# A first sum moved behind the next unit, and the ones of the diagonal added in four instructions

## The chip, the core and the metric

The kernel runs on one core of a Trainium2 chip. The metric is the device time of one execution in microseconds, as the median of several runs. Before the change it is 2434.0 us (three runs, 2433.99 to 2434.66).

TensorE is called PE here, VectorE DVE, ScalarE ACT, GpSimd POOL and SyncE SP, as in the profile.

## The reference, cut to what matters

Four graph layers follow each other on 3125 nodes and 103,125 edges, each followed by a residual sum and a layer norm. Every layer gathers rows of the nodes at the sources of the edges and sums them at their targets. The third one does it for three relations:

```python
src = jnp.concatenate([edge_index[0], self_idx])
dst = jnp.concatenate([edge_index[1], self_idx])
for r in range(N_REL):
    score = jax.nn.leaky_relu(a_s[src] + a_d[dst], NEG_SLOPE)
    mask = jnp.concatenate([edge_type == r, jnp.ones((N,), dtype=bool)])
    score = jnp.where(mask[:, None], score, NEG)
    ...
    rel_out = jax.ops.segment_sum(msg, dst, num_segments=N)
```

What an edge adds depends on its source, its target and its relation alone. So edges with the same three can be counted, and the layers then work with dense matrices of counts. Each layer adds one loop per node, for every relation in the third layer: that is a one on the diagonal of each matrix of counts.

## The kernel before, in words

A first stretch sorts the edges into blocks by their target. `count_edges` then makes the counts, and the layers read them back from memory. The change lies in `count_edges` alone, which takes from about 62 to 392 us of the execution.

**Blocks and units.** There are 25 blocks of 125 nodes. A loop of 25 bodies runs on all five engines, one body per block i. The counts of a block are a tile `stage[slot]`, 125 partitions by 3 relations, 25 blocks and 128 columns, float16, with three slots. A body is cut into 11 units. For a unit, DVE writes one-hot matrices (`lo_room` at L489, `col_room` at L493, six chunks of a pair of instructions, chunk c for units 2c and 2c+1; the sixth chunk is a third as long). PE multiplies them into two of six PSUM banks (L576, six matmuls; the last unit has three), and ACT moves the banks into `stage` (L637). Unit 10 alone is moved by DVE (a CAST at L479), and that only in the next body, behind chunk 0 of that next block: the queue of DVE has CAST, chunks 1 to 5, then chunk 0 of the next block, then the next CAST, which waits for unit 10 of PE.

**Sums.** The counts over all relations are a tile `total` with two slots. PE adds the three relations of a part of `stage` through an identity matrix into banks 6 and 7 (L547), and ACT moves that to `total` (L629). There are four such sums in a body, and the table `SUMS` says behind which unit each stands: the first two belong to the block before (parts 2 and 3 of its columns), the last two to this block (parts 0 and 1). A sum on PE waits until ACT has moved the sum before it (`moved`), since they share the banks 6 and 7. This text calls them sums 0 to 3, and the moves of ACT T0 to T3.

**Diagonal and stores.** When T1 of body i+1 is through, block i is complete, and POOL (loop at L461) adds the identity to its own square of `stage`, all three relations in one instruction (L466, 125 partitions by 375 elements), and to that of `total` (L469, 125 by 125). Both count the semaphore `diag` up. SP waits for both (L656), and for the landing of all earlier stores, and then issues four stores of 800 KB: one for each relation (L660) and one for the total (L662).

**Slots.** ACT may write `total` again only when the block that last used the slot has landed: at T2 of body i it waits for the stores of block i-2 (L626, semaphore `stored`).

The order on each engine is written out by hand; there is no planner.

Of the kernel before, what the change touches and what calls it, by code (L numbers as in the profile page):

```python
# [16 lines left out]
ALU = mybir.AluOpType  # L17
# [4 lines left out]
P = 125  # L22
# [7 lines left out]
R = 3  # L30
# [12 lines left out]
STAGES = 3  # L43
# [364 lines left out]
def count_edges(nc, K, S):  # L408
# [12 lines left out]
    by_act = [n for n in range(UNITS) if n not in BY_DVE]  # L421
    acts = lambda n: sum(i <= n for i in by_act)

    SUMS = {0: (2, True), 3: (3, True), 6: (0, False), 9: (1, False)}
    BY_ACT = len(by_act)

    with ExitStack() as ctx:
# [5 lines left out]
        stage, total = K.stage, K.total  # L433
# [24 lines left out]
        with nc.Block() as block:  # L458
            @block.gpsimd
            def _(pool):  # L460
                with pool.Fori(0, NB) as i:  # L461

                    pool.wait_ge(moved, 4 * i + 7)

                    own = stage[0:P, bass.ds(i % STAGES, 1), :, bass.ds(i, 1), 0:P].rearrange("p a r h d -> p (a r h) d")
                    pool.tensor_tensor(own, own, K.ident16[0:P, 0:P].unsqueeze(1).to_broadcast([P, R, P]), ALU.add  # L466
                                       ).then_inc(diag, 1)
                    own = total[0:P, bass.ds(i % 2, 1), bass.ds(i, 1), 0:P].rearrange("p a h d -> p (a h) d")
                    pool.tensor_tensor(own, own, K.ident16[0:P, 0:P].unsqueeze(1), ALU.add).then_inc(diag, 1)  # L469
                pool.wait_ge(Q.mx, 2)  # L470
                pool.partition_all_reduce(Q.gmax[:, 1], Q.gmax[:, 0], P, bass.bass_isa.ReduceOp.max).then_inc(Q.mxr, 1)

# [55 lines left out]
            def _(pe):  # L528
# [4 lines left out]
                def add_up(i, n, c, before):  # L533

                    done = i - 1 if before else i
                    if before:
                        pe.wait_ge(taken_a, BY_ACT * i + (acts(8) if c == 2 else BY_ACT))
                        if c == 3:
                            pe.wait_ge(taken_v, i + 1)
                    else:  # L540
                        pe.wait_ge(taken_a, BY_ACT * i + BY_ACT + acts(3 * c + 2))
                    slot = (i + STAGES - 1) % STAGES if before else i % STAGES

                    pe.wait_ge(moved, 4 * i + n + 1)
                    for part in range(2 if c < 3 else 1):
                        for r in range(R):
                            ins = pe.matmul(K.ps[0:P, 6 + part, 0:BANKW], K.ident16[0:P, 0:P],  # L547
                                            stage[0:P, bass.ds(slot, 1), r, :, 36 * c + 18 * part:36 * c + 18 * part + 18]
                                            .rearrange("p a h d -> p (a h) d"), start=(r == 0), stop=(r == R - 1))
                    ins.then_inc(summed, 1)  # L550
# [18 lines left out]
                with pe.If(wide < 1):  # L569
                    with pe.Fori(0, NB) as i:  # L570
                        for n in range(UNITS):
# [7 lines left out]
                            ins.then_inc(counted, 1)  # L579
                            if n in SUMS:  # L580
                                add_up(i, list(SUMS).index(n), *SUMS[n])
                with pe.Else():
                    pe.sem_inc(wide_used, 1)
                    with pe.Fori(0, NB) as i:
                        for n in range(UNITS):
# [15 lines left out]
                            ins.then_inc(counted, 1)  # L601
                            if n in SUMS:
                                add_up(i, list(SUMS).index(n), *SUMS[n])

# [14 lines left out]
            def _(act):  # L619
                act.sem_inc(taken_a, BY_ACT)  # L620

                def move_total(i, n, c, before):
                    act.wait_ge(summed, 4 * i + n + 1)
                    if n == 2:

                        act.wait_ge(stored, 64 * i + 64 * (STAGES - 1))  # L626
                    slot = bass.ds((i + 1) % 2 if before else i % 2, 1)
                    out, got = total_move(slot, c)
                    act.activation(out, got, ACT.Copy).then_inc(moved, 1)  # L629

                with act.Fori(0, NB) as i:
                    act.wait_ge(stored, 64 * i + 64)
                    for n in range(UNITS):
                        if n in by_act:
                            act.wait_ge(counted, UNITS * i + UNITS + n + 1)
                            out, got = unit_move(bass.ds(i % STAGES, 1), n)
                            act.activation(out, got, ACT.Copy).then_inc(taken_a, 1)  # L637
                        if n in SUMS:
                            move_total(i, list(SUMS).index(n), *SUMS[n])
                move_total(NB, 0, 2, True)  # L640
# [11 lines left out]
            @block.sync  # L652
            def _(sp):
                sp.sem_inc(stored, 64 * STAGES)
                with sp.Fori(0, NB) as i:
                    sp.wait_ge(diag, 2 * i + 2)  # L656

                    sp.wait_ge(stored, 64 * i + 64 * STAGES)
                    for r in range(R):
                        sp.dma_start(K.counts[r, :, bass.ds(i, 1)].rearrange("p a h d -> p (a h d)"),  # L660
                                     stage[:, bass.ds(i % STAGES, 1), r].rearrange("p a h d -> p (a h d)")).then_inc(stored, 16)
                    sp.dma_start(K.counts_all[:, bass.ds(i, 1)].rearrange("p a h d -> p (a h d)"),  # L662
                                 total[:, bass.ds(i % 2, 1)].rearrange("p a h d -> p (a h d)")).then_inc(stored, 16)
# [1491 lines left out]
def build(nc, args, out):  # L2155
# [5 lines left out]
    with ExitStack() as ctx:  # L2161
# [26 lines left out]
        with nc.cleanup_on_exit():  # L2188
            c0 = ExitStack()
            held = lambda name, shape, dt: c0.enter_context(nc.sbuf_tensor(name, shape, dt, side="right"))  # L2190
            K.stage = held("stage", [ROWS, STAGES, R, NB, PAD], F16)
            K.total = held("total", [ROWS, 2, NB, PAD], F16)
            K.hx = held("hx0", [P, NB, D + 8], F32)
            with ExitStack() as c2:
                sb2 = lambda name, shape, dt: c2.enter_context(nc.sbuf_tensor(name, shape, dt))
                K.keys = sb2("keys", [P, NCH, 2], F32)
                K.group_base = sb2("group_base", [P, SPAN], F32)
                K.iota_col = sb2("iota_col", [P, BANKW], F16)
                K.iota_pair = sb2("iota_pair", [P, GW, 2], F16)
                K.window_lo = sb2("window_lo", [P, SPAN], F16)  # L2200
                K.window_col = sb2("window_col", [P, SPAN], F16)
                K.wide = sb2("wide", [1, 1], I32)
                prepare(nc, K)
                K.lo_room = held("lo_room", [P, PITCH * PAD], BF16)
                K.col_room = held("col_room", [P, PITCH * GW], BF16)
                K.first = Scores(held, lambda n: None, 1, D + 2, K.hx, 3, room=K.col_room)
                count_edges(nc, K)

            layer_one(nc, K, "g0", 0, K.counts_all, col("b0", 0), degree=True, early=True)
            c0.close()  # L2210
# [89 lines left out]
```

## Time and profile before

The profiled execution took 2434.16 us; its span, from the first to the last instruction, is 2432.2 us.

| engine | busy us | share of the span |
|---|---|---|
| PE | 1994.4 | 82% |
| DVE | 1931.5 | 79% |
| ACT | 1692.9 | 70% |
| POOL | 185.2 | 8% |

The shares are means over stretches with different limits, and `count_edges` is one stretch of some 330 us. The page's chain that ended last covers only the last instructions of the kernel, so a stretch in the middle is read from the waits and the timeline of that stretch. Times of a row are counted from the start of the span.

### The profile page before, as it was taken

How to read it: one execution, taken by the hardware profiler on the slowest of the kernel's cores; microseconds unless marked ns; L12 is line 12 of the kernel's file. 1: busy time of each engine (PE TensorE's matmuls, PEld its weight loads, DVE VectorE, ACT ScalarE, POOL GpSimd, SP SyncE). 2: the span in 40 equal slices, each digit the busy share in tenths (PEclk: the TensorE clock that was granted, in tenths of full speed). 3: DMA queues.
4: the chain of work that ended last, by engine and by line, in shares of the span. 5: the costliest groups of instructions: out<-in, count | busy, mean ns of one | idle time of the engine just before them, and what ended most of it. 6: DMA issues, size and time to landing. Idle time of an engine off the chain costs nothing. (4 is left out here: it accounts for less than half of the span.)

```text
span 2432.2 us, 84872 instructions
## 1 busy us (share of the span) xinstructions
PE 1994.4 (82%) x34484; PEld 1809.0 (74%) x34484; DVE 1931.5 (79%) x3432; ACT 1692.9 (70%) x2494; POOL 185.2 (8%) x116
## 2 busy tenths in 40 slices
PE   5788885997997996789668999889998899969745
PEld 5555554996997996668658999689996899959723
DVE  7788885887887887333489999899998999966854
ACT  6799995666666665020079999799997999837622
POOL 3133330000000000000010000000000000002500
PEclk9899997998998998899889999999999999989968
DMA  5266666442442440637333332233322333125201
GB/s 123 112 266 269 269 269 238 129 135 68 132 129 78 125 134 14 217 121 229 109 98 98 105 93 84 68 96 97 105 72 77 92 93 105 31 95 163 81 0 27
DMA packets 179031, 294.75 MB, mean 121 GB/s; under 512 B 6022, under 2 KB 158778, under 8 KB 178750
## 3 DMA queue, kind: packets, MB, share of 16 engines
q1 hardware_dynamic: 178138, 289.07, 36.2%
q8 instruction: 221, 3.62, 0.7%
q0 software_dynamic: 624, 1.66, 0.2%
q14 instruction: 48, 0.39, 0.1%
HBM read 206.04 MB, written 84.47 MB: 119 GB/s over the span
## 5 line engine op out<-in xcount | busy, mean ns | idle before, releaser
L1400 ACT ACTIVATE relmsk<-relad,relthr 125x625 bf16 (+1 forms) x1080 | 770.9, 809 | 19.2 <-DVE relsel L1457 18.6
L1607 PE MATMUL ps<-relmv,relsel 125*128 125x66 f16 x15000 | 735.2, 196 | 33.1 <-DVE relsel L1457 30.9
L1607 PEld LDWEIGHTS ps<-relmv,relsel 125*128 125x128 f16 x15000 | 683.4, 100 | 50.4 <-DVE relsel L1457 31.9
L1611 PE MATMUL ps<-relmv,relct 125*128 125x132 f16 x3750 | 543.9, 229 | 4.3 <-issue 4.3
L1457 DVE TENSOR_TENSOR relsel<-relmsk,relct 125x1920 f16<-125x1920 bf16 (+1 forms) x375 | 422.5, 1127 | 12.4 <-ACT relmsk L1400 12.4
L1452 DVE SCALAR_TENSOR_TENSOR relsel<-relad,relthr,relct 125x625 f16<-125x625 f16 (+1 forms) x420 | 357.9, 861 | 7.8 <-DVE relnum L1486 5.5
L1611 PEld LDWEIGHTS ps<-relmv,relct 125*128 125x128 f16 x3750 | 246.4, 99 | 5.0 <-issue 5.0
L637 ACT ACTIVATE stage<-ps 125x900 f32 x250 | 215.7, 949 | 7.3 <-PE ps L576 7.2
L576 PE MATMUL ps<-col_room,lo_room 125*128 125x150 bf16 x1575 | 143.4, 233 | 36.5 <-ACT stage L637 28.9
L576 PEld LDWEIGHTS ps<-col_room,lo_room 125*128 125x128 bf16 x1575 | 111.8, 98 | 76.2 <-ACT stage L637 60.9
L1728 PE MATMUL ps<-parts,ct 125*128 125x128 f16 x2500 | 150.5, 222 | 15.4 <-issue 12.7
L1728 PEld LDWEIGHTS ps<-parts,ct 125*128 125x128 f16 x2500 | 143.4, 99 | 22.6 <-issue 13.0
L547 PE MATMUL ps<-stage,ident 125*125 (+1 forms) x534 | 128.7, 374 | 33.4 <-ACT total L629 26.5
L1287 PE MATMUL ps<-g1mv,g1sel 125*128 125x130 f16 x2500 | 148.7, 220 | 3.5 <-DVE g1sel L1154 3.5
L1287 PE MATMUL ps<-mv,stage 125*128 125x130 f16 x2500 | 149.2, 220 | 2.9 <-DVE stage L1154 2.9
L1287 PE MATMUL ps<-g2mv,g2sel 125*128 125x130 f16 x2500 | 148.8, 220 | 3.1 <-DVE g2sel L1154 3.1
L1287 PEld LDWEIGHTS ps<-g1mv,g1sel 125*128 125x128 f16 x2500 | 145.6, 97 | 5.4 <-DVE g1sel L1154 3.1
L1287 PEld LDWEIGHTS ps<-g2mv,g2sel 125*128 125x128 f16 x2500 | 145.8, 97 | 5.1 <-DVE g2sel L1154 3.1
L1287 PEld LDWEIGHTS ps<-mv,stage 125*128 125x128 f16 x2500 | 145.8, 97 | 4.4 <-DVE stage L1154 3.7
L493 DVE TENSOR_TENSOR col_room<-iota_pair,window_col 125x1800 bf16<-125x1800 f16 x150 | 148.2, 988 | 0.0
L489 DVE TENSOR_TENSOR lo_room<-iota_pair,window_lo 125x1536 bf16<-125x1536 f16 x150 | 129.9, 866 | 2.6 <-PE ps L530 2.6
L1774 DVE TENSOR_SCALAR z<-ps,dinv,span 125x128 f32 x50 | 16.8, 403 | 133.1 <-PE ps L1728 133.1
(498 smaller groups left out, 2848.3 us busy)
## 6 DMA issues: line engine op xcount, KB each, us to landing
counts<-stage SPq DMA_DIRECT2D x75, 800.0 KB, 4.8
ct<-counts_all SPq DMA_DIRECT2D x75, 800.0 KB, 4.7
relct<-counts SPq DMA_DIRECT2D x75, 800.0 KB, 5.0
counts_all<-total SPq DMA_DIRECT2D x25, 800.0 KB, 7.1
stage<-counts_all SPq DMA_DIRECT2D x25, 800.0 KB, 4.7
g1ct<-counts_all SPq DMA_DIRECT2D x25, 800.0 KB, 4.7
g2ct<-counts_all SPq DMA_DIRECT2D x25, 800.0 KB, 4.6
relad<-ad_rows SPq DMA_DIRECT2D x12, 1250.0 KB
```

The costliest lines, as they stand in the source:

```text
L489: v.tensor_tensor(lo1[:, p0:p1], K.iota_pair[:, 0:PAD].unsqueeze(1).to_broadcast(shape), window_lo[:, bass.ds(i * (PITCH // 2) + p0, p1 - ...
L493: v.tensor_tensor(col1[:, p0:p1], K.iota_pair[:].unsqueeze(1).to_broadcast(shape), window_col[:, bass.ds(i * (PITCH // 2) + p0, p1 - p0)]. ...
L547: ins = pe.matmul(K.ps[0:P, 6 + part, 0:BANKW], K.ident16[0:P, 0:P], stage[0:P, bass.ds(slot, 1), r, :, 36 * c + 18 * part:36 * c + 18 * p ...
L576: ins = pe.matmul(target(n, j, 128), lo1[:, g // 2, 0:128, g % 2], col1[:, g // 2, :, g % 2].rearrange("p (x d) -> p x d", d=2), start=Tru ...
L637: act.activation(out, got, ACT.Copy).then_inc(taken_a, 1)
L1287: ins = pe.matmul(K.ps[:, b, a * F:(a + 1) * F], sel[:, s % 5, a, b], Q.mv[:, s, (2 * p + a) * F:(2 * p + a + 1) * F], start=False, stop=F ...
L1400: act.activation(msk[:, s % 5, n, :, 0:P], ad[:, bass.ds(g % 2, 1), h] .rearrange("p a (b d) -> p (a b) d", d=PAD)[:, :, 0:P], ACT.Relu, b ...
L1452: v.scalar_tensor_tensor(sel[:, s % 5, h, :, 0:P], ad[:, bass.ds(g % 2, 1), h].rearrange("p a (b d) -> p (a b) d", d=PAD)[:, :, 0:P], Q.th ...
L1457: v.tensor_tensor(sel[:, s % 5, H - n:H], msk[:, s % 5, 0:n], c.unsqueeze(1).to_broadcast([P, n, 5, PAD]), ALU.min).then_inc(w.masked, 1)
L1607: pe.matmul(K.ps[:, b, 2 * h * F:2 * (h + 1) * F], sel[:, s % 5, h, b], vs[:, (h * 2 + p) * 2 * F:(h * 2 + p + 1) * 2 * F], start=False, s ...
L1611: ins = pe.matmul(K.ps[:, b, 0:2 * HF].rearrange("p (h a f) -> p h a f", h=H, a=2)[:, :, 1], ct[0:P, s // 5, b, s % 5], vs[:, (4 + p) * HF ...
L1728: ins = pe.matmul(K.ps[:, b, 0:D], ct[0:P, s // 5, b, s % 5], parts[:, s, p], start=(s == 0 and p == 0), stop=(s == NB - 1 and p == 1))
```

## The change

The table `SUMS` puts sum 0 behind unit 1 instead of unit 0, on PE and on ACT at once. POOL adds the ones in four instructions of 125 by 125, one for each relation and one for the total, each counting `diag` up by one, and SP waits for four per block instead of two.

```diff
-    SUMS = {0: (2, True), 3: (3, True), 6: (0, False), 9: (1, False)}
+    SUMS = {1: (2, True), 3: (3, True), 6: (0, False), 9: (1, False)}
...
-                    own = stage[0:P, bass.ds(i % STAGES, 1), :, bass.ds(i, 1), 0:P].rearrange("p a r h d -> p (a r h) d")
-                    pool.tensor_tensor(own, own, K.ident16[0:P, 0:P].unsqueeze(1).to_broadcast([P, R, P]), ALU.add
-                                       ).then_inc(diag, 1)
-                    own = total[0:P, bass.ds(i % 2, 1), bass.ds(i, 1), 0:P].rearrange("p a h d -> p (a h) d")
-                    pool.tensor_tensor(own, own, K.ident16[0:P, 0:P].unsqueeze(1), ALU.add).then_inc(diag, 1)
+                    for own in [stage[0:P, bass.ds(i % STAGES, 1), r, bass.ds(i, 1), 0:P] for r in range(R)] + \
+                            [total[0:P, bass.ds(i % 2, 1), bass.ds(i, 1), 0:P]]:
+                        own = own.rearrange("p a h d -> p (a h) d")
+                        pool.tensor_tensor(own, own, K.ident16[0:P, 0:P].unsqueeze(1), ALU.add).then_inc(diag, 1)
...
-                    sp.wait_ge(diag, 2 * i + 2)
+                    sp.wait_ge(diag, 4 * i + 4)
```

One line goes, so that lines behind it have a number less by one in the changed kernel.

The start of a body on ACT, before: the rows at L637 are moves of units out of `ps`, the row at L629 is T0, and the ISA rows carry the waits.

```order
L637 ISA [waits count_counted]
L637 ACTIVATE stage<-ps 125x2x75x6
L623 ISA
L629 ISA [waits count_summed]
L629 ACTIVATE total<-ps 125x2x25x18
L635 REGISTER_ALU
L637 ISA [waits count_counted]
L637 ACTIVATE stage<-ps 125x2x75x6
```

The same place with the change (L636 are the units, L628 is T0):

```order
L636 ISA [waits count_counted]
L636 ACTIVATE stage<-ps 125x2x75x6
L634 REGISTER_ALU
L636 ISA [waits count_counted]
L636 ACTIVATE stage<-ps 125x2x75x6
L622 ISA
L628 ISA [waits count_summed]
L628 ACTIVATE total<-ps 125x2x25x18
```

The move of unit 1 now stands ahead of T0, so that T0, with its wait for the sum, has two moves of units ahead of it in the body. PE has its matmuls in the same order: units 0 and 1, then the six matmuls of sum 0.

The loop of POOL before: the ISA rows set registers, the first of them also waits for `moved`.

```order
L466 ISA [waits count_moved]
L466 ISA
L466 TENSOR_TENSOR stage<-stage,ident 125x3x125
L469 ISA
L469 TENSOR_TENSOR total<-total,ident 125x125
```

And with the change:

```order
L468 ISA [waits count_moved]
L468 ISA
L468 TENSOR_TENSOR stage<-stage,ident 125x125
L468 ISA
L468 TENSOR_TENSOR stage<-stage,ident 125x125
L468 ISA
L468 TENSOR_TENSOR stage<-stage,ident 125x125
L468 ISA
L468 TENSOR_TENSOR total<-total,ident 125x125
```

One instruction over three squares has become three over one square each, with a row that sets registers ahead of each; the wait stands ahead of the first alone, as before.

## Rows read from the trace of the kernel before

**Rows 1.** Waits from 0 to 720 us: who waited for whom; total us, times, longest.

```profile
POOL stage L466 <- ACT total L629: 227.0, 25, 31.4
...
ACT total L629 <- DMA counts_all<-total: 6.8, 12, 4.8
```

**Rows 2.** Timeline, two bodies: start us, duration us, engine, line, count, idle before.

```profile
231.26 0.63 DVE L479 CAST stage<-ps 125x450 f32 x1 [1.68 <-PE ps L576]
...
240.89 1.09 DVE L493 TENSOR_TENSOR col_room<-iota_pair,window_col 125x1800 bf16<-125x1800 f16 x1
...
243.46 2.04 SPq L660 DMA_DIRECT2D counts<-stage  x3
...
253.04 0.92 ACT L629 ACTIVATE total<-ps 125x900 f32 x1 [0.18 <-DMA counts_all<-total]
...
255.89 0.63 DVE L479 CAST stage<-ps 125x450 f32 x1 [1.67 <-PE ps L576]
```

**Rows 3.** Timeline, one body: DVE, ACT, PE and POOL around T0 and T1.

```profile
243.51 0.63 DVE L479 CAST stage<-ps 125x450 f32 x1 [1.53 <-PE ps L576]
...
244.07 0.59 PE L576 MATMUL ps<-col_room,lo_room 125*128 125x150 bf16 x6 [0.79 <-ACT stage L637]
...
244.84 0.93 ACT L637 ACTIVATE stage<-ps 125x900 f32 x1
...
245.04 1.36 PE L547 MATMUL ps<-stage,ident 125*125 x6 [0.38 <-ACT total L629]
...
246.60 0.92 ACT L629 ACTIVATE total<-ps 125x900 f32 x1 [0.83 <-PE ps L547]
...
247.43 2.55 ACT L637 ACTIVATE stage<-ps 125x900 f32 x3
...
249.67 0.95 DVE L489 TENSOR_TENSOR lo_room<-iota_pair,window_lo 125x1536 bf16<-125x1536 f16 x1
249.83 0.57 ACT L629 ACTIVATE total<-ps 125x450 f32 x1
...
250.54 1.09 DVE L493 TENSOR_TENSOR col_room<-iota_pair,window_col 125x1800 bf16<-125x1800 f16 x1
...
250.78 4.20 POOL L466 TENSOR_TENSOR stage<-stage,ident 125x375 f16 x1 [7.66 <-ACT total L629]
...
253.13 1.08 DVE L493 TENSOR_TENSOR col_room<-iota_pair,window_col 125x1800 bf16<-125x1800 f16 x1
...
254.94 0.42 POOL L469 TENSOR_TENSOR total<-total,ident 125x125 f16 x1
```

**Rows 4.** Timeline of the first blocks: adds of POOL beside DVE, and the first stall.

```profile
91.80 1.25 POOL L466 TENSOR_TENSOR stage<-stage,ident 125x375 f16 x1 [31.36 <-ACT total L629]
92.22 1.65 DVE L489 TENSOR_TENSOR lo_room<-iota_pair,window_lo 125x1536 bf16<-125x1536 f16 x1
...
93.02 1.13 POOL L469 TENSOR_TENSOR total<-total,ident 125x125 f16 x1
...
93.79 1.31 DVE L493 TENSOR_TENSOR col_room<-iota_pair,window_col 125x1800 bf16<-125x1800 f16 x1
...
103.96 0.92 ACT L629 ACTIVATE total<-ps 125x900 f32 x1 [4.80 <-DMA counts_all<-total]
...
108.13 0.62 DVE L479 CAST stage<-ps 125x450 f32 x1 [5.77 <-PE ps L576]
...
115.61 3.99 POOL L466 TENSOR_TENSOR stage<-stage,ident 125x375 f16 x1 [15.77 <-ACT total L629]
116.17 0.42 DVE L489 TENSOR_TENSOR lo_room<-iota_pair,window_lo 125x512 bf16<-125x512 f16 x1
```

**Rows 5.** Timeline of the end of counting: the last CAST, the last adds.

```profile
378.83 0.62 DVE L479 CAST stage<-ps 125x450 f16<-125x450 f32 x1 [3.38 <-PE ps L576]
...
390.97 0.90 POOL L466 TENSOR_TENSOR stage<-stage,ident 125x375 f16 x1 [14.37 <-ACT total L629]
...
391.82 0.42 POOL L469 TENSOR_TENSOR total<-total,ident 125x125 f16 x1
```

## The prediction, as it was put on record

> **What bounds the kernel now.** I read first the waits of the counting stretch, then the timeline of single bodies. Two waits stand out [rows 1]: POOL waits 227.0 us for T1, which costs nothing in itself, and ACT waits at T2 for stores of the total 12 times in 25 bodies. That is small in sum (6.8 us, of which 4.8 is one early stall), but it is the mark of a closed ring. Follow one block through two bodies [rows 2]. The CAST starts at 231.26. DVE then runs without a gap to the end of chunk 0's second instruction at 240.89 + 1.09 = 241.98: 10.72 us. SP issues the stores at 243.46: 1.48 us for the two adds and SP's start. ACT's T2 begins at 253.04, after a wait for the store of the total: 9.58 us. The CAST of that body starts at 255.89: 2.85 us. Sum: 10.72 + 1.48 + 9.58 + 2.85 = 24.63, and that is exactly 255.89 - 231.26, two bodies. Two bodies cannot be shorter than this chain.
>
> Why DVE stands in it: the add of POOL that starts at 250.78 takes 4.20 us, although the same instruction took 0.90 where DVE did nothing of the kind [rows 3, 5]. It ends at 254.98, 0.77 behind the end of DVE's last instruction at 253.13 + 1.08 = 254.21. So in the steady bodies POOL gets nowhere until DVE pauses.
>
> From the CAST at 108.13 to that at 378.83 [rows 4, 5] there are 22 bodies of 12.305 us, or 11 rings of 24.6.
>
> **Part 1, sum 0 behind unit 1.** Now ACT waits 0.83 for sum 0, behind one unit [rows 3]. PE could not start the sum before T3 had been moved: it idled 0.38 and more between unit 0 (244.07 + 0.59) and 245.04. Unit 1 takes 0.59 at most and mostly fits into that gap, so the sum still begins near 245.04, and T0 stays near 246.60. But ACT has moved unit 1 (0.80, a third of 249.83 - 247.43) by then. T1 comes 0.80 earlier: 249.03 instead of 249.83, or 5.52 instead of 6.32 behind the CAST at 243.51. Taken alone, a body of ACT would be about 11.3: ten units at 0.80, three moves at 0.83 (246.60 to 247.43), the half one at 0.42, and some 0.4 of waits that stay. But T0 and T1 are in no term of the ring: DVE's run, the adds, the stores and the way from T2 to the CAST hold none of it. ACT comes to T2 about a microsecond sooner and waits there for the store. Worth in the ring: nothing, as long as POOL waits for DVE's pause. If that cover goes, up to 12.305 - 11.3 = 1.0 us a body.
>
> **Part 2, four adds.** If they begin in DVE's pause, their length is a term. Two adds ended at 254.94 + 0.42 = 255.36, 1.15 behind the pause's start [rows 3]. For 125 elements there are three prices: 0.28 from the end of the DVE instruction that held it up (94.15 - 93.87, [rows 4]), 0.37 from the end of one add to the end of the next where nothing disturbs (392.24 - 391.87, [rows 5]), and 0.42 as the whole row. Four adds are then 1.12 at the least, 1.68 at the most; I take 0.28 + 3 x 0.37 = 1.39, since the later adds stand behind another add as in rows 5. Against 1.15 that is +0.24 a ring (-0.03 to +0.53). SP's wait asks for all four, as it did for both, so no store starts earlier.
>
> The Trainium skill (GPSIMD Engine Reference, Performance versus the Vector engine) puts a two-input add at about 2.6 cycles an element, which would make 4 x 125 as long as 375 + 125 and the ring unchanged, a time of 2435.2. The rows disagree: 125 elements take 0.42 and 375 take 0.90 [rows 5], not a third.
>
> The start: block 0's adds ran between DVE instructions (91.80 to 94.15, [rows 4]). Two more adds have two more DVE instructions of about 1.0 to wait for, 2.0 later, and bodies 0 and 1 come some 1.2 earlier by part 1, so the first stall, which ends at 103.96 with the landing of block 0, ends about 0.8 later (0 to 2). The end: the last adds run undisturbed with nothing beside them, 0.42 + 3 x 0.37 = 1.53 instead of 1.27: +0.26.
>
> **Sum.** 2434.16 (the profiled execution, 0.16 above the median) + 11 x 0.24 + 0.8 + 0.26 = **2437.9**. With the bounds of the adds (-0.3 to +5.8) and of the start: 2434 to 2442.
>
> **Rivals.**
>
> *A, the adds run between DVE's instructions (faster).* Twice POOL did get in while DVE was busy: in block 0, both adds ended right behind one DVE instruction, and the next one of DVE was stretched instead [rows 4]. The moment may decide. At 91.80 the add started 0.42 ahead of DVE's next instruction and won; at 115.61 it started 0.56 ahead (116.17) and lost, for 3.99 us; in the steady bodies it starts 0.24 into the row of 250.54, far ahead of the next, and loses [rows 3, 4]. With T1 0.80 earlier POOL starts at 249.98, in the row of 249.67, 0.56 ahead of 250.54. That is the losing number, but by 0.14 alone, and on a different pair of instructions; early and late blocks could also differ in something else. If the adds win, they end behind four DVE instructions from 250.6 on, before chunk 0. Each stretches DVE by 0.22 (1.31 against 1.09), a body of DVE is 10.72 + 4 x 0.22 = 11.60, and the ring falls below twice that. Then part 1 counts too, and DVE bounds: 22 x (12.305 - 11.60) = 15.5 less, with start and end about 2419.7.
>
> The Trainium skill (SBUF — State Buffer, Who interferes with whom) says that a DVE instruction with two SBUF inputs contends with a GpSimd instruction that reads SBUF, and that whichever comes first has the shared ports for a whole instruction while the other blocks. Read strictly, POOL would wait for one DVE instruction and then go: case A, 2419.7. The steady rows speak against it: POOL waited from 250.78, and the DVE instruction of 253.13 still went ahead of it [rows 3]. The rows of block 0 agree with it.
>
> *B, the fourth add is left out of the pause (slower).* Part 1 makes the first free body, behind the stall, about 11.3 long. DVE's pause is then 11.3 - 10.72 = 0.6, plus 0.63 of the CAST, which is no add of two SBUF tiles: 1.2 against 1.39 for four adds. If POOL loses the ports between its adds, the add of the total waits for the next pause, some 11 us later, once; the stall that follows makes the later pauses wide. That is about 10 us more, 2448. It decides when the pause is shorter than the four adds and DVE goes ahead of a waiting add. For it: the steady rows. Against: an add that stands behind another got in at 94.15.
>
> *C, the 4.20 us are the price of the broadcast form, not of DVE.* Then four plain adds are done at once, ACT bounds at 11.3, and the time is about 2434 - 22 x 1.0 = 2412. The 0.90 of the same form in rows 5 speaks against it.
>
> **Chances.** The forecast's case 0.53, A 0.28, B 0.10, C 0.03, anything else 0.06. A measurement of this kernel can tell 0.2%, here 4.9 us, from no change. The forecast's own range is 2434 to 2442; its upper part lies past 2438.9, so I count 0.38 of its 0.53 as the same and 0.15 as slower. Faster is A and C, 0.31. Slower is 0.15, B and a part of the rest: 0.28. Same: 0.41. The range reaches down to A, since that is more than 2 in 10, and leaves B and C out: 2418 to 2442.
>
> **What the changed profile would show.** Right: ACT's wait of 0.83 at T0 is down to about 0.2; T1 stands 5.5 behind the CAST; POOL's first add starts 6.5 behind the CAST and lasts about 4.4, to the pause; four adds end 1.4 behind DVE's last instruction; T2 waits a microsecond or more for the store in most bodies; two bodies take 24.9. Wrong: POOL's first add lasts under 1.5 us in the steady bodies and DVE rows of 1.3 appear beside it (A), or one body shows an add of some 11 us (B).

## The result, and the profile after

The changed kernel takes 2441.99 us (median of 14 runs, 2436.22 to 2443.99) against 2434.19 before (14 runs, 2432.83 to 2438.72). The ratio is 1.0028, with a 95% interval of 1.0020 to 1.0035: slower by 7.8 us, 4.9 to 8.5 by the interval. The forecast was 2437.9, slower by 3.7 to 3.9. The sum had the direction and the place of the loss; about half of its size was not foreseen.

The profiled execution took 2442.53 us, its span 2440.3. Its waits from 0 to 720 us (who waited for whom; total us, times, longest) answer to [rows 1]:

```profile
POOL stage L468 <- ACT total L628: 215.0, 24, 30.4
...
ACT total L628 <- DMA counts_all<-total: 27.5, 14, 7.1
```

ACT's wait at T2 for the store of the total has gone from 6.8 to 27.5 us: T1 and the units come earlier, and ACT waits at the store instead. The timeline of two late bodies answers to [rows 2, 3] (start us, duration us, engine, line, count, idle before):

```profile
297.30 0.63 DVE L478 CAST stage<-ps 125x450 f32 x1 [0.90 <-PE ps L575]
...
302.83 0.56 ACT L628 ACTIVATE total<-ps 125x450 f32 x1
...
303.78 5.28 POOL L468 TENSOR_TENSOR stage<-stage,ident 125x125 f16 x3 [5.95 <-ACT total L628]
...
306.92 1.09 DVE L492 TENSOR_TENSOR col_room<-iota_pair,window_col 125x1800 bf16<-125x1800 f16 x1
...
307.71 0.92 ACT L628 ACTIVATE total<-ps 125x900 f32 x1 [1.86 <-DMA counts_all<-total]
...
309.01 0.42 POOL L468 TENSOR_TENSOR total<-total,ident 125x125 f16 x1
...
309.78 2.03 SPq L659 DMA_DIRECT2D counts<-stage  x3
...
310.56 0.63 DVE L478 CAST stage<-ps 125x450 f32 x1 [2.55 <-PE ps L575]
...
319.35 0.93 ACT L628 ACTIVATE total<-ps 125x900 f32 x1 [0.25 <-DMA counts_all<-total]
...
322.20 0.63 DVE L478 CAST stage<-ps 125x450 f32 x1 [0.93 <-PE ps L575]
```

Walk the ring as before. DVE's last instruction ends at 306.92 + 1.09 = 308.01, 10.71 behind the CAST. The four adds end at 309.43, 1.42 later (1.15 before). SP issues at 309.78, T2 of the next body begins at 319.35, 9.57 later, and the CAST follows at 322.20, 2.85 later. The two bodies take 24.90 instead of 24.63. They are no longer alike: 13.26 and 11.64. The ring ties a body to the one after the next, so it fixes the sum of two bodies and leaves their split free. In the long one T2 waits 1.86, in the short one 0.25.

The first blocks and the end of counting answer to [rows 4, 5]:

```profile
91.66 3.18 POOL L468 TENSOR_TENSOR stage<-stage,ident 125x125 f16 x3 [30.42 <-ACT total L628]
...
94.80 1.13 POOL L468 TENSOR_TENSOR total<-total,ident 125x125 f16 x1
...
109.89 0.63 DVE L478 CAST stage<-ps 125x450 f32 x1 [7.63 <-PE ps L575]
...
385.38 0.63 DVE L478 CAST stage<-ps 125x450 f16<-125x450 f32 x1 [4.16 <-PE ps L575]
...
398.56 1.18 POOL L468 TENSOR_TENSOR stage<-stage,ident 125x125 f16 x3 [15.92 <-ACT total L628]
...
399.69 0.42 POOL L468 TENSOR_TENSOR total<-total,ident 125x125 f16 x1
```

The CAST behind the first stall stands at 109.89 instead of 108.13, and the last one at 385.38 instead of 378.83. The 22 bodies between them, taken as 11 rings, are now 25.04 a ring (275.49 / 11) instead of 24.61: 4.8 us. The four adds of the end take 1.55 instead of 1.27.

Ring and late bodies do not give the same figure: 24.90 against a mean of 25.04. Other bodies are longer. In five of them the way from T2 to the next CAST takes 3.24 to 3.94 instead of 2.85. Two stretches of windows show one of these and then the undisturbed body from above (from:to, length us; busy of PE, PEld, DVE, ACT, POOL; granted TensorE clock; DMA share; GB/s):

```profile
131.90:135.90 4.00, 2.90 (x13) 2.10 (x14) 0.56 (x2) 3.86 (x5) 1.95 (x4) 0.67 0.25 101
...
307.70:310.60 2.90, 1.56 (x9) 1.05 (x9) 0.35 (x2) 2.89 (x4) 1.73 (x4) 1.00 0.00 0
```

The granted clock was 0.67 in the first and 1.00 in the second. Of the two levels, 1.2 and 2.4 GHz, that is the lower one for two thirds of the first stretch. The timeline shows the same at sum 3 behind T2, the first row from a body with the long way (169.4:173.4 had a granted clock of 0.68), the second from the undisturbed one:

```profile
170.49 2.23 PE L546 MATMUL ps<-stage,ident 125*125 x6 [2.15 <-ACT total L628]
...
308.77 1.36 PE L546 MATMUL ps<-stage,ident 125*125 x6 [2.11 <-ACT total L628]
```

The same six matmuls take 2.23 instead of 1.36. In the trace of before, three stretches of the same place (240.6:243.6, 253:256, 265:268.2) had 1.00. PE idled some 2.1 us ahead of both rows above, so such an idle does not always lower the clock; but in each of the five bodies that lost time PE had idled 1.93 to 2.24 us at this place.

### The profile page after: what moved, and what is told of

It is laid out like the page before. It is cut to its first block and busy times, and to the rows that moved or that the text cites. A ratio compares the mean times of both kernels' runs of the same rounds, so it can differ in the third digit from the quotient of the medians.

```text
span 2440.3 us, 84972 instructions
## 1 busy us (share of the span) xinstructions
PE 1984.1 (81%) x34484; PEld 1809.2 (74%) x34484; DVE 1936.9 (79%) x3432; ACT 1693.6 (69%) x2494; POOL 203.2 (8%) x166
## 5 line engine op out<-in xcount | busy, mean ns | idle before, releaser
L1456 DVE TENSOR_TENSOR relsel<-relmsk,relct 125x1920 f16<-125x1920 bf16 (+1 forms) x375 | 417.0, 1112 | 11.7 <-ACT relmsk L1399 11.7
L1451 DVE SCALAR_TENSOR_TENSOR relsel<-relad,relthr,relct 125x625 f16<-125x625 f16 (+1 forms) x420 | 365.4, 879 | 8.3 <-DVE relnum L1485 6.9
L636 ACT ACTIVATE stage<-ps 125x900 f32 x250 | 215.9, 945 | 9.1 <-PE ps L575 8.9
L575 PEld LDWEIGHTS ps<-col_room,lo_room 125*128 125x128 bf16 x1575 | 116.8, 100 | 66.7 <-ACT stage L636 38.4
L546 PEld LDWEIGHTS ps<-stage,ident 125*125 125x125 f16 x534 | 71.9, 141 | 79.4 <-issue 61.7
```

What stands on the lines that cost most here:

```text
L575: ins = pe.matmul(target(n, j, 128), lo1[:, g // 2, 0:128, g % 2], col1[:, g // 2, :, g % 2].rearrange("p (x d) -> p x d", d=2), start=Tru ...
L1451: v.scalar_tensor_tensor(sel[:, s % 5, h, :, 0:P], ad[:, bass.ds(g % 2, 1), h].rearrange("p a (b d) -> p (a b) d", d=PAD)[:, :, 0:P], Q.th ...
L1456: v.tensor_tensor(sel[:, s % 5, H - n:H], msk[:, s % 5, 0:n], c.unsqueeze(1).to_broadcast([P, n, 5, PAD]), ALU.min).then_inc(w.masked, 1)
```

## The experiments

The theory was the ring: the two parts act on different terms, the adds on the ring, the sum on nothing that counts. The rivals were that the earlier T1 lets POOL in between DVE's instructions (A), that the move itself costs something, and that the price lies in the form of the adds (C).

**The move alone.** Before, with the table alone changed:

```diff
-    SUMS = {0: (2, True), 3: (3, True), 6: (0, False), 9: (1, False)}
+    SUMS = {1: (2, True), 3: (3, True), 6: (0, False), 9: (1, False)}
```

> Only sum 0 goes behind unit 1; POOL keeps its two adds. Theory of the ring (DVE's run of 10.7, the adds behind it, the stores, T2 to the CAST; two bodies cannot be shorter): the move stands outside the ring, two bodies stay 24.6, T2 waits about a microsecond longer for the store, and the time is that of before plus what TensorE's clock loses in longer waits at T2, 0 to +4 us. Rival M (the move itself is the loss of 7.8 us): +6 to +9 us. Rival G (ACT bounds, the move gains): -10 us or more.

Measured: 2423.69 us, median of 12 runs; ratio 0.9976 (0.9958 to 0.9994). The median tells little here, since the times fall into two groups: seven from 2420.4 to 2423.8 and five from 2432.5 to 2439.5. The profiled execution is one of the seven. One of its bodies:

```profile
248.85 0.63 DVE L479 CAST stage<-ps 125x450 f32 x1
...
253.90 0.56 ACT L629 ACTIVATE total<-ps 125x450 f32 x1
...
254.83 1.02 POOL L466 TENSOR_TENSOR stage<-stage,ident 125x375 f16 x1 [9.65 <-ACT total L629]
255.02 1.65 DVE L489 TENSOR_TENSOR lo_room<-iota_pair,window_lo 125x1536 bf16<-125x1536 f16 x1
...
255.82 1.13 POOL L469 TENSOR_TENSOR total<-total,ident 125x125 f16 x1
256.59 1.31 DVE L493 TENSOR_TENSOR col_room<-iota_pair,window_col 125x1800 bf16<-125x1800 f16 x1
...
260.62 0.63 DVE L479 CAST stage<-ps 125x450 f32 x1
```

This is rival A with two adds. POOL starts 0.19 ahead of DVE's next instruction, gets in, and DVE's two next ones are stretched (1.65 for 0.95, 1.31 for 1.08). A body is 11.77, the CASTs of the steady bodies wait 0.14 us at most, and T2 waits for a store only in the first stall. The theory's "worth nothing" is wrong for these runs; the rival that the move costs something is wrong for them as well.

**The move alone, twice more**, one run each with a profile, to see the other group:

> Sum 0 behind unit 1 alone, unaltered, for a second trace; its times fell in two groups, near 2422 and near 2436. In the first group POOL's add starts 0.18 us ahead of a DVE instruction and gets in, body 11.77. If a trace of the second group comes, the theory expects POOL's add to start about 6.47 us behind the CAST, to wait for DVE's pause, and two bodies of 24.6 or a little more. Rival (another cause of the two groups): the same add pattern in both.

> Sum 0 behind unit 1 alone, as in the run before it, once more for a third trace, since an execution can fall into either of the two groups: the same is expected of both theories.

Measured: 2433.26 and 2438.74 us, beside 2435.66 for before (7 runs). Two bodies of the first:

```profile
292.91 0.63 DVE L479 CAST stage<-ps 125x450 f32 x1 [0.92 <-PE ps L576]
...
299.36 5.01 POOL L466 TENSOR_TENSOR stage<-stage,ident 125x375 f16 x1 [6.23 <-ACT total L629]
303.04 0.92 ACT L629 ACTIVATE total<-ps 125x900 f32 x1 [1.60 <-DMA counts_all<-total]
...
305.89 0.63 DVE L479 CAST stage<-ps 125x450 f32 x1 [2.27 <-PE ps L576]
...
317.53 0.63 DVE L479 CAST stage<-ps 125x450 f32 x1 [0.92 <-PE ps L576]
...
327.60:331.50 3.90, 2.78 (x13) 1.91 (x14) 0.64 (x1) 3.83 (x5) 1.78 (x2) 0.69 0.26 105
```

Here POOL starts 6.45 behind the CAST, not 5.98, waits 5.0 us for DVE's pause, and the two bodies take 24.62: the ring of before, unchanged by the move, split 12.98 and 11.64. So the same program has two patterns, and each tends to keep itself up. Where POOL gets in, the CAST is late against ACT, T1 stands 5.05 behind it, and the next add starts early enough again. Where POOL waits, the CAST is early, T1 stands 5.52 behind it, and the next add comes too late again. The hold is not perfect. In the trace of the first group POOL got in in all 22 steady bodies. In this one it got in once, at 337.62. The next add started at 349.26, 0.18 ahead of DVE's next instruction as in the first group, and still waited 5.49 us.

The last line is a stretch behind T2 with a granted clock of 0.69; this body's CAST, at 331.51, came 3.85 behind T2. The other trace of this group (2438.74 us) has the same at the CASTs of 181.54 and 280.51: 3.45 and 3.44 from T2 instead of 2.85, with a granted clock of 0.77 in 178.1:181.5 and in 277.1:280.5. From its CAST at 107.20 to the one at 379.20 the 22 bodies take 272.00 us, against 270.70 before, and these two make 1.2 of the 1.3. POOL does two adds there, so the clock loss comes with the move, not with the four adds.

**The adds alone.** The changed kernel with the old table:

```diff
-    SUMS = {1: (2, True), 3: (3, True), 6: (0, False), 9: (1, False)}
+    SUMS = {0: (2, True), 3: (3, True), 6: (0, False), 9: (1, False)}
```

> Only the diagonal is split into four adds; sum 0 stays behind unit 0. Ring: the four adds end 1.4 instead of 1.15 us behind DVE's last instruction, 11 rings by 0.25 to 0.3 are +2.7 to +3.3, the last adds +0.3, the first stall +0 to +2: +3 to +5 us together, and bodies that stay nearly equal in length, with T2 waiting less than with the move, so no loss of clock. Rival S (the four adds are the whole loss): +7 to +9 us. Rival M: 0 to +1 us.

Measured: 2441.41 us (7 runs); ratio 1.0027 (1.0016 to 1.0038), so +7.2 us, 3.9 to 9.2. That is more than the theory's +3 to +5, and it lies in the band of rival S, by which the adds are the whole loss. Two bodies:

```profile
259.60 0.63 DVE L478 CAST stage<-ps 125x450 f32 x1 [2.04 <-PE ps L575]
...
266.87 4.49 POOL L468 TENSOR_TENSOR stage<-stage,ident 125x125 f16 x3 [7.89 <-ACT total L628]
...
271.32 0.42 POOL L468 TENSOR_TENSOR total<-total,ident 125x125 f16 x1
...
281.65 0.92 ACT L628 ACTIVATE total<-ps 125x900 f32 x1 [0.56 <-DMA counts_all<-total]
...
284.51 0.63 DVE L478 CAST stage<-ps 125x450 f32 x1 [2.04 <-PE ps L575]
```

Plain squares of 125 wait as long as the broadcast form did, so C falls. The adds end at 271.74, two bodies are 24.91, and T2 to the CAST is 2.86; in no steady body is it over 2.94, and PE idles 1.5 us at most ahead of that sum. Over the whole stretch a ring is 24.885 (+0.27, 3.0 in eleven); the first stall is 1.84 longer; the end 0.27. These are 5.1 us of the 7.2. In this trace most of the rest lies behind the counting, in code that is the same. From the last add to the end the traces here take 3.2 us less to 4.0 more than the one of before, so the rest is not assigned to a cause.

**The changed kernel once more**, for its clock:

> The changed kernel unaltered, for a second trace. If TensorE's clock takes part in the loss, the bodies with more than 2.9 us from T2 to the next CAST are again those with a lower granted clock in that stretch, and all others have 2.85. If something else stretches that way (the add of POOL, the CAST behind DVE), such bodies have the full clock.

Measured: 2441.9 us. In three steady bodies the way from T2 to the CAST was over 3: 3.71, 3.16 and 3.09; in the others it was 2.93 at most. Windows of the first of them and of a body without:

```profile
182.10:185.90 3.80, 2.69 (x12) 1.77 (x13) 0.26 (x2) 3.75 (x5) 1.64 (x4) 0.71 0.26 108
...
207.90:210.80 2.90, 1.56 (x9) 1.05 (x9) 0.21 (x2) 2.90 (x4) 1.55 (x4) 1.00 0.09 35
```

The others had 0.83 and 0.86; three stretches of bodies without the long way (207.9:210.8, 257.9:260.9, 332.9:335.8) had 1.00. Way and clock go together in this trace as in the other one.

**The ones added by DVE.** The changed kernel, but DVE adds the ones in two instructions between chunks 4 and 5 of the next body, and POOL only those of the last block. Two clears on ACT are added for slots that are read before they are written; SP's count starts higher to match.

```diff
+                def ones_before(i):
+                    v.wait_ge(moved, 4 * i + 3)
...
+                    v.tensor_tensor(own, own, K.ident16[0:P, 0:P].unsqueeze(1).to_broadcast([P, R, P]), ALU.add
+                                    ).then_inc(diag, 2)
...
+                            if c == 4:
+                                ones_before(i)
```

> The changed order with sum 0 behind unit 1, and DVE adds the ones itself, in two instructions between chunks 4 and 5 of the next body (POOL only those of the last block). Ring: the adds no longer wait for DVE's pause and end about 8.7 us behind the CAST instead of 12.1; the ring falls to about 21, under two bodies of ACT (11.3) and DVE (10.7 + 0.45 = 11.2), so a body is 11.3 to 11.5 and the time 18 to 22 us less than before. Rival (the loss lies in the stores or in the sums themselves, POOL's adds are beside the path): within 4 us of before.

And the same with sum 0 behind unit 0:

> As the run with the ones added by DVE, but sum 0 behind unit 0 as before. Ring: with the ring gone ACT bounds with its wait of 0.83 at T0, a body is 12.2 to 12.25, and the time is 1 to 3 us less than before; the difference to the run with sum 0 behind unit 1 is then what the move is worth without the ring, some 0.8 us a body, 17 to 20 us. Rival (DVE or POOL bounded both): both runs alike.

Measured: 2405.52 us (4 runs; ratio 0.9885, 0.9871 to 0.9900) and 2423.36 (5 runs; 0.9958, 0.9945 to 0.9971). A body of the first:

```profile
246.70 0.62 DVE L485 CAST stage<-ps 125x450 f32 x1 [0.16 <-PE ps L585]
...
252.24 0.56 ACT L638 ACTIVATE total<-ps 125x450 f32 x1
...
254.74 0.35 DVE L476 TENSOR_TENSOR stage<-stage,ident 125x375 f16 x1
...
255.01 0.22 DVE L479 TENSOR_TENSOR total<-total,ident 125x125 f16 x1
255.08 0.99 ACT L638 ACTIVATE total<-ps 125x900 f32 x1
...
255.57 2.03 SPq L669 DMA_DIRECT2D counts<-stage  x3
...
257.99 0.63 DVE L485 CAST stage<-ps 125x450 f32 x1 [0.18 <-PE ps L585]
```

And of the second:

```profile
247.17 0.63 DVE L485 CAST stage<-ps 125x450 f32 x1 [0.97 <-PE ps L585]
...
250.27 0.93 ACT L638 ACTIVATE total<-ps 125x900 f32 x1 [0.84 <-PE ps L556]
...
259.26 0.63 DVE L485 CAST stage<-ps 125x450 f32 x1 [0.97 <-PE ps L585]
```

SP issues 8.87 behind the CAST instead of 12.48, T2 waits for no store, and a body is 11.29 with the sum behind unit 1 and 12.09 with it behind unit 0. ACT's wait of 0.84 at T0 and DVE's 0.97 at the CAST stand in the second alone. So the move is worth 17.8 us (2423.36 - 2405.52) once the ring is out of the way: some 0.8 in each of 22 bodies, the 0.80 by which part 1 had T1 earlier, and 11.29 is the body of about 11.3 that it had worked out for ACT. Both gained more than expected, since the first stall went too: the CAST of [rows 4] at 108.13 stands at 100.03 in the first. That is the best version here, 28.7 us ahead of before and 36.5 ahead of the changed kernel.

**The total stored first.** The changed kernel, POOL untouched; SP issues the store of the total ahead of the three others, under a semaphore of its own, and T2 waits for that alone:

```diff
-                        act.wait_ge(stored, 64 * i + 64 * (STAGES - 1))
+                        act.wait_ge(total_stored, 16 * i + 16)
...
+                    sp.dma_start(K.counts_all[:, bass.ds(i, 1)].rearrange("p a h d -> p (a h d)"),
+                                 total[:, bass.ds(i % 2, 1)].rearrange("p a h d -> p (a h d)")).then_inc(total_stored, 16)
```

> The changed kernel, POOL with its four adds as it is, but SP stores the total first and ACT waits at T2 for that store alone (a semaphore of its own); the three relations follow. Ring: three of four stores leave the ring, about 5 of its 24.9 us, and two bodies could be about 20; then ACT or DVE bound, a body is 11.3 where POOL's adds wait for the pause and 11.6 to 11.8 where they run between DVE's instructions: 14 to 22 us less than before. Rival (POOL's wait for DVE is what costs, whoever waits for the store): the time of the changed kernel, 5 to 9 us more than before.

Measured: 2410.97 us (4 runs), beside 2435.66 for before; ratio 0.9901 (0.9884 to 0.9917). The gain of 24.7 is above the 14 to 22 expected; the first stall shrank here too, and the CAST of [rows 4] at 108.13 stands at 102.21.

```profile
207.43 0.63 DVE L478 CAST stage<-ps 125x450 f32 x1 [0.52 <-PE ps L575]
...
213.90 5.51 POOL L468 TENSOR_TENSOR stage<-stage,ident 125x125 f16 x3 [5.57 <-ACT total L628]
216.03 0.93 ACT L628 ACTIVATE total<-ps 125x900 f32 x1
218.88 0.63 DVE L478 CAST stage<-ps 125x450 f32 x1 [0.51 <-PE ps L575]
...
219.37 0.42 POOL L468 TENSOR_TENSOR total<-total,ident 125x125 f16 x1
220.14 0.34 SPq L659 DMA_DIRECT2D counts_all<-total  x1
```

POOL waits as ever, and its last add even runs beside the next CAST. But in the steady bodies T2 waits for no store, and a body is 11.45. What bounded was the closed ring, not POOL's wait in itself: it can be opened at the store as well as at the adds.

## Why the prediction was right, and where it was wrong

**What bounds.** Shown. The ring from DVE's run over adds, SP, stores and T2 to the CAST after the next gave 24.63 for two bodies before, 24.90 after, 24.62 with the move alone where POOL waits, and it was gone in the three versions that opened it, two with the ones added by DVE and one with the total stored first.

**Part 1.** T1 stands 5.53 behind the CAST, where 5.52 was worked out, and T0 no longer waits. Its price of nothing holds as long as POOL waits for the pause, and the 0.8 a body that it would bring came when the ring was opened. Two things were missed. First, the earlier T1 makes the bodies uneven. The prediction had T2 wait a microsecond or more in most bodies; late in the stretch it does so in every second one (1.86 against 0.25), and in some of these the wait is followed by a lower granted clock. The bodies at 121.71, 158.62, 196.07, 247.00 and 322.20 all lie on the path that ends at 385.38, and lose 1.09 + 1.04 + 0.93 + 0.42 + 0.39 = 3.9 us there. The prediction put this at nothing: its way from T2 to the CAST stayed at 2.85. Second, the earlier T1 can let POOL in, below.

**Part 2.** The length of four adds in the pause came out as 1.42 for 1.39, and a ring as +0.27 for +0.24: 3.0 us in eleven rings instead of 2.64, as the adds alone have it. The end cost +0.28 for +0.26. The start came out near its size by luck. Between the CASTs of 65.90 and 109.89 lie 43.99 us, against 43.03 before: +0.96, near the +0.8 of the forecast, but both pieces are smaller than put. Four adds that each wait for one DVE instruction made the stalled body 1.83 longer instead of 2.0, as the adds alone show too (1.84), and part 1 gave back 0.9 instead of 1.2. A further 0.8 of the late CAST at 109.89 is there at the first CAST of counting already (65.90 for 65.10); the other traces have that one between 0.5 earlier and 1.3 later, and the changed kernel both times late, so it is not assigned.

**The sum.** The trace has 4.8 in the 22 steady bodies where 2.64 stood. The path through them is not eleven rings but ten, and two bodies of 11.54, at 135.87 and 173.32, in which POOL did get in and DVE bounds. The long ways from T2, put down to the clock, make 3.9 and the adds 2.5 in ten rings; the two bodies take 23.08 instead of a ring of 24.61, 1.5 less. With start and end that is 6.0 us, or 6.8 with the 0.8 at the start of counting, of the 8.4 between the two profiled executions (2442.53 - 2434.16). Another 1.0 is that the last adds begin 13.18 behind the last CAST instead of 12.14, which other traces have between 10.03 and 12.45; the rest is within what later stretches scatter. The chances put slower at 0.28, behind no change at 0.41 and even faster at 0.31, because +3.7 was less than a measurement can tell; with the clock in the sum slower would likely have come first. The median lies inside the range, which ends at 2442, by 0.01 us, and that end stood for longer adds and a longer stall, not for what came: that is luck. The missing term is the clock. That it goes with the long bodies is shown in four traces; that it causes them is argued from rows, as no run here held the clock up to see the time come back. By the medians the adds alone make 7.2, and the move alone, in the five slower of its twelve runs (median 2436.08), 1.9. Together that is 9.1 for a loss of 7.8, so how much the clock makes in the median of the runs stays open.

**Rival A.** The number that was called the losing one, 0.56 ahead of DVE's next instruction, lost in every late body where it stood, and the forecast chose rightly. What it did not see is that the same move with two adds has a second pattern, in which they start 0.19 ahead and win. By their times seven of the twelve runs belong to it, of which one was profiled. It gave some 11 us (2420.4 to 2423.8, where A had 2419.7). The four adds break this pattern: at 141.90 in the changed kernel, where POOL got in, the four ended 1.3 later behind the CAST than two did in the move alone, and in the next body the first add started 0.02 ahead of DVE's next instruction and lost. The same happened at 179.39 and 191.01. So the split adds probably have a second price, the gain that the move would have had in part of the runs.

Over all traces with adds on POOL, a first add that started 0.06 to 0.49 us ahead of a full-size `lo_room` instruction, within the `col_room` one before it, got in 36 of 37 times; one that started 0.02 or less ahead of it lost all four times, and one that started within a `lo_room` instruction got in 8 of 107 times. Why the start decides is open, and the one miss of the 37 (at 349.26, above) shows that it does not decide alone. The Trainium skill (SBUF — State Buffer, Who interferes with whom) calls the shared pair of ports an exclusive lock, and says that issue order, not the shape, decides who blocks. The stretched DVE rows agree (1.65 for 0.95 behind an add). An add that waits 5.01 us while five DVE instructions pass it does not follow from that rule as the prediction read it, one instruction and then the other, and here the measurement decides.

**Rivals B and C.** Both fell. In B the fourth add was to be left behind for 11 us. In the bodies at 147.41, 184.86 and 210.65 the pause was too short for four, and the last two adds simply went on beside the next CAST, 0.12 to 0.92 behind its start. What they held up was DVE's next instruction, by some 0.2 us. C fell with the adds alone.

## What to carry to other kernels

Where a store's landing frees a buffer, follow one block through as many bodies as there are slots: what stands in that ring counts with its full length once a lap, and a gain anywhere else shows only when the ring is opened. An instruction that waits for a pause of another engine costs what is behind it in the pause, so splitting it is paid for by the fixed part of each piece; look first whether the other engine can do it in its own order, or whether the transfer that is waited for can go first. And a kernel whose times fall into two groups has to be profiled more than once before its mechanism is named.

## What the runs showed of the hardware

- DVE does the add of the ones in 0.35 us for 125 by 375 and 0.22 for 125 by 125, where POOL takes 0.90 and 0.42 undisturbed, and up to 5.49 for the larger one beside DVE (349.26, the move alone, second trace).
- A POOL add of two SBUF tiles can be passed by five DVE instructions in a row, or go behind the first; which of the two mostly went with a start that differs by half a microsecond (0.57 ahead of DVE's next instruction at 299.36, 0.19 at 254.83).
- Adds of POOL that follow each other closely keep their turn between DVE's instructions (91.66 to 95.93), each one's wait being one DVE instruction.
- Idle times of PE of some 2 us, once in two bodies, were followed by a granted clock of 0.67 to 0.86 in some bodies and of 1.00 in others, with two adds on POOL as with four; where it fell, the six matmuls of a sum took up to 2.23 us instead of 1.36.
